# The first expert pairs worked on inside the last steps of attention, with a list of blocks that comes in two parts

## What was changed

The list of blocks is made in two parts. The first part (the first 96 blocks, 48 pairs, all full) is computed on VectorE in small pieces between the operations of steps 62 and 63, from the counts of the first 58 tiles, and SyncE starts loading pairs as soon as that part is there. The second part is made in pieces inside the pairs 4 to 12 and 16. Pairs 0 and 1 are worked on at the end of the last step but one, pairs 2 and 3 inside the last step. In the last two steps the rank products, the row numbers and the statistics of the third norm come earlier in the queues. The 16 fills are all issued by ScalarE, one in every second pair from pair 4 on; the dummy region is filled by one transfer at the start instead of 16 near the end. The first 40 pairs are unrolled instead of 16. On GpSimd the two bias additions of a step come ahead of the copies of the rows to be sent. The core of the diff:

```diff
+FIRST = 96
+LIST_AT = TILES - 2
+MAGIC = 1.5 * 2.0 ** 23
...
-HALF_AT = 5
+DRAIN = TILES + 2
+MIXED = 4
+HALF_AT = 1
...
-            for j in range(2 * RING):
+            for j in range(MIXED, 2 * E + RING):
                 body(j, j % RING)
-            with eng.Fori(2, PAIRS // RING) as r:
+            with eng.Fori(2 * E // RING + 1, PAIRS // RING) as r:
                 for u in range(RING):
...
+            sp.dma_start(sent[DUMMY:ROWS, :], A["c_fill"][E * P:, :].bitcast(F32)).then_inc(S["zeroed"], 16)
...
-            for b in range(SPARE):
-                sp.dma_start(sent[DUMMY + b * P:DUMMY + (b + 1) * P, :], A["c_fill"][(E + b) * P:(E + b + 1) * P, :].bitcast(F32)).then_inc(S["zeroed"], 16)
-            sp.wait_ge(S["zeroed"], 16 * SPARE)
-            sp.wait_ge(S["t_tail"], 1)
-            for e in range(0, E // 2, 2):
-                fill_tail(sp, e)
-            sp.wait_ge(S["f_sent"], 32 * TILES)
-            sp.wait_ge(S["t_table"], 1)
-
             def load(j, u):
                 both = sp.value_load(entry(0, j), min_val=0, max_val=PLACES * PLACES - 1)
                 for a, r in enumerate((both % PLACES, both // PLACES)):
                     sp.dma_start(rows_in[:, u, a, :], sent[bass.ds(r * P, P), :]).then_inc(S[f"e_in{u}"], 16)
 
 
+            sp.wait_ge(S["t_table"], 1)
+            sp.wait_ge(S["f_sent"], 32 * (LIST_AT - SKEW["ffn"]))
             for j in range(RING):
-                if j < E // 2:
-                    sp.wait_ge(S[f"tail{j}"], 32)
                 load(j, j)
-                if E // 2 + 2 * j < E:
-                    fill_tail(sp, E // 2 + 2 * j)
-            with sp.Fori(1, PAIRS // RING) as r:
+            for r in range(1, 3):
+                for u in range(RING):
+                    sp.wait_ge(S[f"e_out{u}"], r * 32)
+                    load(r * RING + u, u)
+            with sp.Fori(3, FIRST // 2 // RING) as r:
+                for u in range(RING):
+                    sp.wait_ge(S[f"e_out{u}"], r * 32)
+                    load(r * RING + u, u)
+            sp.wait_ge(S["f_sent"], 32 * TILES)
+            sp.wait_ge(S["t_filled"], 16 * E)
+            sp.wait_ge(S["t_table"], 2)
+            sp.wait_ge(S["zeroed"], 16)
+            with sp.Fori(FIRST // 2 // RING, PAIRS // RING) as r:
                 for u in range(RING):
...
                                            k_s[64 * kv:64 * kv + 64, :, b + 1:b + 1 + 2 * WIN], start=False, stop=True, tile_position=(64 * kv, b))
                     mm.then_inc(S["s_sc"], 1)
+                if isinstance(i, int) and i == LIST_AT + 2:
+                    pe.wait_ge(S["f_base"], b_f)
+                    rows_of(1, FIRST)
+                    pe.wait_ge(S["t_table"], 1)
                 if runs("cross", i):
                     wait(pe, "x_q", n_x)
...
                     read(("s_done", b_s, 1), ("f_topi", b_f, 1))
                     pe.matmul(M0[:, 2 * P:2 * P + E], xT_f[:], w_router[:], start=True, stop=True).then_inc(S["f_lg_ps"], 1)
+                if i >= DRAIN:
+                    ranks()
+                if i == LAST_STEP:
+                    pair(2, 2)
                 if runs("ffn", i):
                     for c in range(4):
...
                     pe.matmul(M2[:, 248:376], w_sq[:], xT_s[:, WIN:WIN + P], start=True, stop=True)
                     pe.matmul(M2[:, 376:504], w_sk[:], xT_s[:, WIN:WIN + P], start=True, stop=True).then_inc(S["s_qk_ps"], 1)
-                if runs("ffn", i):
-                    wait(pe, "f_hot", n_f)
-                    read(("x_v", n_x, 1), ("s_v", n_s, 1), ("f_base", b_f, 1))
-                    for part in range(2):
-                        for s in range(2):
-                            mm = pe.matmul(M3[:, part * E:(part + 1) * E], tri[:, part, :], hot[:, s, :], start=(s == 0), stop=(s == 1))
-                    mm.then_inc(S["f_rank_ps"], 1)
+                if i < DRAIN:
+                    ranks()
+                if i == LAST_STEP - 1:
+                    pe.wait_ge(S["w_late"], 16 * 2)
+                    pe.wait_ge(S["w_half"], 2)
+                    pair(0, 0)
+                    pair(1, 1)
                 if runs("self", i):
                     wait(pe, "s_e", n_s)
...
                     cross_transposes(2)
+                if i == LAST_STEP:
+                    pair(3, 3)
                 if runs("ffn", i):
                     wait(pe, "f_h", n_f)
...
+            def rows_of(part, blocks):
+
+                pe.wait_ge(S["t_offsets"], part)
+                for r in range(2):
+                    mm = pe.transpose(M3[0:1, 2 * P + r * PAIRS:2 * P + r * PAIRS + blocks // 2], entries[0:blocks // 2, r:r + 1], ident[0:blocks // 2, 0:blocks // 2])
+                mm.then_inc(S["t_rows"], 1)
...
             def pair(j, u):
                 static = isinstance(j, int)
+                if static and j == 2:
+                    pe.wait_ge(S["x_done"], TILES)
+                    pe.wait_ge(S["f_topi"], TILES)
+                if static and j == MIXED:
+                    pe.wait_ge(S["f_done"], TILES)
+                    pe.wait_ge(S["f_base"], TILES)
+                if static and j == 14:
+                    rows_of(2, BLOCKS - FIRST)
+                if static and j == 18:
+                    pe.wait_ge(S["t_table"], 2)
                 if static or u == 0:
                     expert_at.clear()
...
                     wait(act, "f_top", n_f)
                     nc.scalar.activation(tile(GATE, "ffn", i), top[:, 0:2], ACT.Tanh, scale=0.5).then_inc(S["f_gate"], 1)
+                if i == LAST_STEP:
+                    pair(2, 2)
...
                     nc.scalar.activation(th_f[:], M1[:, 0:SH], ACT.Tanh, scale=0.5).then_inc(S["f_th"], 1)
+                if i == LAST_STEP:
+                    pair(3, 3)
                 if runs("self", i):
...
                 if runs("ln1", i):
                     normed("ln1", 0, ("s_xT_ps", before("ln1", i), 1))
+                if i == LAST_STEP - 1:
+                    pair(0, 0)
+                    pair(1, 1)
                 if runs("ln3", i):
...
             GU = [PS[:, 5, :], PS[:, 6, :]]
-            act.wait_ge(S["t_tail"], 1)
-            for e in range(1, E, 2):
-                fill_tail(act, e)
-
             def pair(j, u):
                 static = isinstance(j, int)
+                if static and j == MIXED:
+                    act.wait_ge(S["t_tail"], 1)
+                if static and MIXED <= j < MIXED + 2 * E and j % 2 == 0:
+                    fill_tail(act, (j - MIXED) // 2)
                 if not static or 0 <= j - 1 < PAIRS:
...
+            def summed_up(sums, n):
+
+                for k, by in enumerate((1, 2, 4, 8)):
+                    dve.wait_ge(S["t_step"], n + k)
+                    nc.vector.tensor_tensor(sums[:, (k + 1) % 2, E:], sums[:, k % 2, E:], sums[:, k % 2, E - by:2 * E - by], ALU.add).then_inc(S["t_step"], 1)
+
+            def list_first(p):
+
+                if p == 0:
+                    dve.wait_ge(S["f_base"], LIST_AT - SKEW["ffn"])
+                    nc.vector.tensor_tensor(count[:], base[:], base0, ALU.subtract).then_inc(S["t_step"], 1)
+                if p == 1:
+                    dve.wait_ge(S["t_step"], 1)
+                    nc.vector.tensor_scalar(blocks[:], count[:], 1.0 / P, (0.5 - P / 2) / P, ALU.mult, ALU.add).then_inc(S["t_step"], 1)
+                if p == 2:
+                    dve.wait_ge(S["t_step"], 2)
+                    nc.vector.tensor_scalar(ends[:, 0, E:], blocks[:], MAGIC, MAGIC, ALU.add, ALU.subtract).then_inc(S["t_step"], 1)
+                if p == 3:
+                    dve.wait_ge(S["t_step"], 3)
+                    nc.vector.tensor_scalar(weight[:], ends[:, 0, E:], -1.0, float(REGION // P), ALU.mult, ALU.add).then_inc(S["t_step"], 1)
+                    summed_up(ends, 4)
+                if p == 4:
+                    dve.wait_ge(S["t_step"], 8)
+                    nc.vector.tensor_tensor(past[:], block_no.rearrange("p (t a) -> p t a", a=1).to_broadcast([P, 2, E]), ends[:, 0:1, E:].to_broadcast([P, 2, E]), ALU.is_ge).then_inc(S["t_step"], 1)
+                if p == 5:
+                    dve.wait_ge(S["t_step"], 9)
+                    nc.vector.tensor_reduce(of[:], past[:], AX.X, ALU.add).then_inc(S["t_step"], 1)
+                    dve.wait_ge(S["t_step"], 10)
+                    nc.vector.tensor_tensor(past[:], past[:], weight[:].rearrange("p (a e) -> p a e", a=1).to_broadcast([P, 2, E]), ALU.mult).then_inc(S["t_step"], 1)
+                if p == 6:
+                    dve.wait_ge(S["t_step"], 11)
+                    nc.vector.tensor_reduce(at[:], past[:], AX.X, ALU.add).then_inc(S["t_step"], 1)
+                if p == 7:
+                    dve.wait_ge(S["t_step"], 12)
+                    nc.vector.tensor_tensor(at[:], block_no, at[:], ALU.add).then_inc(S["t_step"], 1)
+                if p == 8:
+                    dve.wait_ge(S["t_step"], 13)
```

(170 more changed lines are left out.)

37 lines of the change are left out of this document (3 added, 34 removed).

## What the kernel has to compute

```python
x = x + attn(layernorm(x))                    # 8 heads, 2 key/value heads, window 32
x = x + xattn(layernorm(x), ctx)              # 16 heads
xf = layernorm(x)                             # 8192 tokens in all
top_vals, top_idx = top_k(xf @ router_w.T, 2)
gates = sigmoid(top_vals)
moe = sum over the two experts e of gates * (silu(xf @ gate_e) * (xf @ up_e)) @ down_e
shared = (silu(xf @ sg.T) * (xf @ su.T)) @ sdown.T
x = x + moe + shared
```

## The kernel as it stood

| what | us |
|---|---|
| measured, median of 3 | 1061.29 |
| the profiled execution, its time | 1061.71 |
| the profiled execution, its span | 1059.9 |
| TensorE busy (share) | 933.3 (88%) |
| VectorE busy | 826.0 (78%) |
| GpSimd busy | 625.8 (59%) |

### One profiled run, no edit

The page is one execution under the profiler, slowest core; times in us unless marked ns, Lnnn a source line. Parts: engine busy times, 40 slices in busy tenths (PEclk is TensorE's granted clock), DMA queues, the critical chain, the costliest instruction groups (busy, mean ns, idle before and its releaser), DMA issues. The chain is left out here.

```text
span 1059.9 us, 37440 instructions
## 1 busy us (share of the span) xinstructions
PE 933.3 (88%) x11305; PEld 697.0 (66%) x11306; DVE 826.0 (78%) x2431; ACT 708.2 (67%) x2203; POOL 625.8 (59%) x1238
## 2 busy tenths in 40 slices
PE   3799999999999999999999999999983888888800
PEld 2467777777777777777777777777662666666500
DVE  2378999999999999999999999999883345445448
ACT  3477888888888888888888888888751344444400
POOL 1236666666666666666666666666543377777720
PEclk9999999999999999999999999999996799999955
DMA  5000000000000000000000000000011333333359
GB/s 185 8 15 21 22 28 24 25 25 25 25 23 25 25 27 22 27 22 27 23 27 25 25 25 24 26 23 23 19 54 45 92 103 105 104 104 103 96 190 307
DMA packets 69348, 56.88 MB, mean 54 GB/s; under 512 B 10432, under 2 KB 63424, under 8 KB 69184
## 3 DMA queue, kind: packets, MB, share of 16 engines
q1 hardware_dynamic: 50944, 31.58, 10.3%
q0 software_dynamic: 8704, 17.91, 5.1%
q10 hardware_dynamic: 9536, 5.30, 1.7%
HBM read 32.66 MB, written 24.20 MB: 54 GB/s over the span
## 5 line engine op out<-in xcount | busy, mean ns | idle before, releaser
L1021 POOL DMA_INDIRECT made_rows<-rows_out,rows_in x144 | 137.9, 958 | 65.4 <-issue 38.7
L1007 POOL DMA_INDIRECT sent_rows<-rows_sent,row_i x128 | 130.8, 1022 | 61.0 <-issue 59.2
L756 DVE TENSOR_REDUCE max_x<-PS 128x8 f32<-128x960 f32 x128 | 147.6, 1153 | 4.6 <-PE PS L357 4.4
L369 PE MATMUL PS<-pack_first,z_x 128*120 128x128 f32 x1024 | 148.5, 278 | 1.6 <-DVE z_x L763 1.6
L763 DVE TENSOR_TENSOR z_x<-PS,max_x 128x960 f32<-128x960 f32 x128 | 147.3, 1151 | 2.3
L597 ACT ACTIVATE e_x<-PS 120x512 f32<-120x512 f32 x256 | 141.7, 616 | 6.3 <-PE PS L369 5.9
L357 PE MATMUL PS<-k_x,q_x 32*128 32x480 f32 x512 | 139.3, 620 | 0.0
L593 ACT ACTIVATE xn_ln<-X,shift_ln,rstd_ln 128x128 f32<-128x128 f32 x192 | 91.4, 525 | 70.4 <-POOL shift_ln L973 70.4
L998 POOL TENSOR_TENSOR k_x<-kp_x,pack_first 128x480 f32<-128x480 f32 x64 | 63.4, 990 | 105.3 <-ACT kp_x L651 105.3
L970 POOL TENSOR_TENSOR rstd_ln<-var_ln,minus_half 128x1 f32<-128x1 f32 x192 | 106.5, 555 | 29.5 <-POOL var_ln L967 28.6
L369 PEld LDWEIGHTS PS<-pack_first,z_x 128*120 128x120 f32 x1024 | 116.0, 139 | 4.5 <-DVE z_x L763 1.8
(11 more groups left out here) (151 smaller groups left out, 2234.3 us busy)
## 6 DMA issues: line engine op xcount, KB each, us to landing
rows_in<-sent_rows SPq DMA_DIRECT2D x144, 64.5 KB, 1.9
back<-made_rows SPq DMA_DIRECT2D x32, 256.0 KB, 5.4
X<-x SPq DMA_DIRECT2D x64, 64.0 KB, 1.8
out<-X ACTq DMA_DIRECT2D x32, 128.0 KB, 5.0
ctx_now<-ctx SPq DMA_DIRECT2D x64, 60.0 KB, 1.8
made_rows<-rows_out,rows_in POOLq DMA_INDIRECT x144, 2.3
w_up<-gate_up SPq DMA_DIRECT2D x1, 2048.0 KB, 7.9
sent_rows<-rows_sent,row_i POOLq DMA_INDIRECT x128, 2.4
```

The costliest lines, as they stand in the source:

```text
L369: mm = pe.transpose(TR[c % 2][0:SK, j * P:(j + 1) * P], z_x[:, 4 * c + j, :], ident[:])
L756: nc.vector.tensor_reduce(max_x[:, 8 * half:8 * half + 8], SC[1 - half][:, :, 0:4 * SK].rearrange("p b (h k) -> p b h k", k=SK), AX.X, ALU ...
L1007: nc.gpsimd.indirect_dma_start(sent[:, :], bass.IndirectOffsetOnAxis(row_i[:, s:s + 1], 0), rows_sent[:, s, :], None).then_inc(S["f_sent"] ...
L1021: nc.gpsimd.indirect_dma_start(made[:, :], bass.IndirectOffsetOnAxis(rows_in[:, u, a, D:W].bitcast(U32), 0), rows_out[:, u, a, :], None).t ...
```

## Timing with the edit

Run time went down by 1.2%.

The changed kernel took 1049.35 us (median of 10 runs, 1047.99 to 1056.85) against 1062.3 us of the kernel before in the same comparisons: a ratio of 0.9881, 95% interval 0.9858 to 0.9904. The prediction was 1046.5 us with a range of 1040 to 1055 us, and the measured time lies inside it. The profiled execution took 1048.25 us, its span is 1046.3 us. Single executions scatter by a few microseconds around their median, so times are read from the comparisons and positions from the traces.

The account below looks back on a forecast made before the run. GpSimd's stores were taken to bound the kernel, its end following the first store. 20 us gained less 3, 2 and about 0.5 left some 14.5 us: 1046.5 us forecast, range 1040 to 1055.

Parts of the forecast that it names:

- The stores bound the expert stage, and the end follows the first store: GpSimd's 144 stores, 137.9 us, run almost without a gap from the first; the kernel's end moves as much as it.
- The first store can follow the last scatter, near 814 us, 20 us gained: Between attention and first store: four pairs inside the drain take list and loads off the path; 834.0 becomes about 814 us.
- The list adds about 3 us to steps 62 and 63: On busy VectorE: the list's first part, some sixteen dependent small operations, adds about 3 us to these steps.
- The first pairs starve the stores by 2 us: Just behind the drain: with TensorE at 0.50 of its clock, the first pairs keep stores waiting an estimated 2 us.
- the fills mostly fit: On ScalarE inside 16 pairs: fills should mostly fit where ScalarE waits; the sum takes off about 0.5 us more.
- the worst case of the prediction: All 16 fills, 1.17 us each, stand on the product-tanh-product chain, costing 18.7 us; with list and low clock about 1065 us.

## Afterwards

### Why the prediction was right, and where its terms were off

**The main cause.** The kernel became 1.19% faster (12.95 us between the medians, 1062.3 to 1049.35), in the main because the first of GpSimd's 144 stores starts 13.03 us earlier (820.97 instead of 834.00 us) and the queue of stores behind it is nearly full in both kernels. It starts earlier for two reasons of like size. The loads of the first pairs no longer wait until all tiles are scattered: with them held back again, in the kernel without pairs in the drain (the last steps of attention, in which fewer and fewer tiles are under way), that kernel went from 1054.6 to 1061.55 us. And the pipeline of the pairs is filled inside the drain: with the first four pairs taken out of it the kernel took 1054.6 us instead of 1049.35. With both undone the median showed no gain (ratio 1.0003, 0.9985 to 1.0021), though the list and the fills were still off the path. The trace of that kernel is of the fastest of its ten executions, and there the first store was still 2.87 us earlier than before the change, so a smaller part that list and fills give by themselves is not ruled out.

**"The stores bound the expert stage, and the end follows the first store": right, but not quite one for one.** The 144 stores take 137.9 us in both traces, and the stretch from the start of the first to the end of the last is 182.99 us before and 183.97 after. With one of the two stores per pair left out, the last store ended 10.56 us earlier (1.26 of it the last store itself) and the kernel took 1037.53 us in its one run. The margin is small: without that store the pairs ran at 2.42 us each by their own chain of products, tanh and copies, with it at 2.56. And with the four pairs taken out of the drain, the first store moved by 5.64 us and the last by only 3.70. The Trainium skill, "Perfetto Trace Analysis", section "DMA Instruction — SWDGE (GPSIMD)", says that such a row ends when the descriptors are made, not when the data have moved. The trace agrees: a store's row is 0.96 us, and the profile's page of the kernel before gives 2.3 us from its issue to its landing.

**"The first store can follow the last scatter, near 814 us, 20 us gained": the step that was mis-sized.** The prediction had the first store at 814 us, or 817 us with the list's 3 us; it came at 820.97. Both kernels send (scatter) the rows of tile 61 at nearly the same time, 796.69 and 796.91 us, so the difference arose in the last steps: from that send to the first store it is 37.31 us before and 24.06 after, 13.25 gained where 20 had been counted. The miss has two parts. The last scatter ends at 815.85 us instead of 813.68, 2.17 us later. And the first store does not follow it: GpSimd stands idle for 5.12 us until the copy of pair 0 is there, a wait that the prediction put at nothing.

That wait comes from the order of the work. The code of the pairs is itself a pipeline: the down product and the copy of pair 0 stand in the call of pair 3, near the end of the last step, and TensorE comes to them behind all that is issued before. The gate and up products of pair 1 begin only at 812.66 us, behind the rank products of the last tile (which count each token's place among its expert's rows); the last tile's shared expert follows at 815.38, the products of pair 2 at 817.08, and only at 818.55 the down product of pair 0. Two things make this queue longer. TensorE is at 0.50 of its clock from 797 to 818 us, so a pair's four gate and up products take 2.07 us there and 1.13 behind it. And the early routing (rank products and row numbers ahead of the shared expert), which the prediction had not priced at all, backfires in the last step but one: TensorE waits 2.12 us for the router's choice, and the shared expert's eight matmuls (2.05 us) and the output product of cross-attention stand behind that wait. Without pairs in the drain, the sends of tiles 61 and 62 are still 10.59 us apart instead of 8.63 before, with the clock down. In the kernel with one store per pair, where the early order met a clock of 1.00 until 804 us, they are 8.77 us apart, and with the early order kept for the last step alone and the clock up 7.35. So order and clock each count for 1.4 to 1.8 us there, by one execution of each kernel. The kernel with the early order in the last step alone took 1045.57 us (ratio 0.9836, 0.981 to 0.9863, against 0.9858 to 0.9904 with the change); how much of that is the order and how much a clock that stayed up longer is open.

On the clock, the Trainium skill, "TensorE: Matmul & The Clock Gate", section "What's actually happening", says that the gate grants the full or the half rate by how busy TensorE has lately been. The traces agree as far as they go: 1.00 through the steady steps, 0.50 from some point in the drain on, and 1.00 again near 817.9 us, after TensorE had worked without a gap from 812.7 us on.

**"The list adds about 3 us to steps 62 and 63": right.** Between the sends of tiles 57, 58, 59 and 60, in steps 61 to 64, the intervals are 12.32, 12.21 and 11.18 us after the change and 11.63, 11.28 and 10.25 before: 2.55 us more. No run leaves the list's pieces out, so that they are the cause is argued from their place alone.

**A gain that the prediction did not see.** The diff also moves the halving of the down weights on GpSimd from step 5 to step 1 (`HALF_AT`), and this puts the sends from tile 2 on 3.65 us ahead; put back to step 5, the lead is gone (0.05 us behind). Of it 2.4 us were left at tile 56, and the list used them up, so that the list seems free in the trace as a whole. At the end of the kernel this gain is seen in the trace (last store 3.06 us later without it), not clearly in the times (1050.59 us, ratio 0.9904, 0.9865 to 0.9942).

**"The first pairs starve the stores by 2 us", "the fills mostly fit": about right.** One gap of 1.69 us instead of the usual 0.30 follows the first pair's stores, and the stretch of the stores is 0.98 us longer than before. The fills leave no mark: five gate and up products behind the drain, with a fill beside every second pair, start 2.45 to 2.59 us apart (823.64, 826.09, 828.62, 831.15, 833.74). So the worst case of the prediction, fills wholly on the chain, did not come about.

In sum, about 14.5 us had been forecast and 12.95 came. That the two lie so close is in part luck. The drain gave 6.75 us less than counted, and three things made up for most of it: the lead from the earlier halving, which the prediction did not have and which paid for the list; the stores' stretch and the fills, which cost about 1.5 us less than the 2.5 set down for them; and a weighted sum that took 1.55 us less in the trace, for a reason that no run shows.

### What to carry to other kernels

When a queue is full to the end, time its first entry and follow that back: what fills the pipeline in front of it can be won there, up to what the producers behind the first entry can keep up with (5.64 us at the first store were 3.70 at the last). Work mixed into the drain of an earlier stage is not free: here it stood in the same queue as the last tiles' work, and TensorE ran at half clock. Count it from the drain's own rows, ask in which later call the first result really comes out, and look at what an earlier place for one operation pushes behind its wait. A small one-time operation on a busy engine cost less here while the pipeline was still filling.

### What the runs showed of the hardware that was not expected

When TensorE's clock falls in the drain differs between kernels with nearly the same work up to there. Counted from the send of tile 61 it fell 0.4 to 0.5 us later in the changed kernel and in both kernels without pairs in the drain, 1.7 us later with the halving back in step 5, 4.8 us later with one store per pair, 6.2 us later in the kernel before, and 10.3 us later with the early routing in the last step alone; each is one execution. In the changed kernel it fell near 797.4 us, before the wait that the early routing causes (799.5 to 801.6 us), so that wait is not what brought it down there. The eight matmuls of the shared expert in the last step but one took 2.05 us in the changed kernel, 1.27 us with one store per pair, where the clock fell while they ran, and 1.14 us with the early routing in the last step alone, with the clock up.

Leaving half of the stores out made the pairs only 0.14 us faster each: two limits, 2.52 us on GpSimd and 2.42 us on the pair chain, lay that close together.
